# Row maxima written as float16 into the stacked queries, and the values' low part summed on TensorE

**Trace summary.** How to read it: one execution, slowest core, us unless ns; L and a number is a source line. 1 busy time by engine, 2 the same in 40 slices (tenths; PEclk the granted TensorE clock), 3 DMA queues, 4 the chain that set the end, 5 groups by cost and what they waited for, 6 DMA issues and landing times.

```text
span 195.1 us, 3131 instructions; the slowest of 8 cores (193.8 to 195.1 us)
## 1 busy us (share of the span) xinstructions
PE 150.7 (77%) x1174; PEld 82.6 (42%) x1174; DVE 159.8 (82%) x312; ACT 103.4 (53%) x141; POOL 55.3 (28%) x51
## 2 busy tenths in 40 slices
PE   4789898899599599595987849569896758476771
PEld 1245344444255346354454516233575334344330
DVE  2778977878858959899598995999968989967962
ACT  3268797908338353562546754710568665546610
POOL 6400351002403606050060423401122057444700
PEclk9999999999789969999699997999999996957576
DMA  5999799387034180643506470000000000000001
GB/s 160 218 298 319 222 144 251 115 231 199 3 108 108 31 168 19 92 127 108 108 0 129 108 131 13 3 0 0 3 0 0 0 3 2 2 3 0 0 0 54
DMA packets 5054, 16.97 MB, mean 87 GB/s; under 512 B 560, under 2 KB 816, under 8 KB 5040
## 3 DMA queue, kind: packets, MB, share of 16 engines
q1 hardware_dynamic: 5040, 16.78, 34.4%
HBM read 16.52 MB, written 0.26 MB: 86 GB/s over the span
## 4 chain that ended last, share of the span: by engine, by line
PE 43%; DVE 33%; issue 8%; DMA 6%; ACT 6%; SPq 1%; POOL 1%; DVEq 0%
PE psS L1047 12%; PE psBW L1047 11%; DMA slots<-in_w_qkv 6%; DVE qs L915 5%; DVE neg_max L908 4%; DVE w_qkv L665 3%; DVE attn L939 3%; PE psT L1061 3%; PE psS L1114 2%; PE psO L1171 2%; PE psBW L1132 1%; PE psS L1112 1%; DVE w_o L665 1%; PE psBW L1144 1%; PE psBW L1140 1%
## 5 line engine op out<-in xcount | busy, mean ns | idle before, releaser
L449 POOL TENSOR_TENSOR p_lo<-p,p_hi 128x1536 f16<-128x1536 f32 (+2 forms) x11 | 30.3, 2752 | 83.0 <-PE psO L1173 54.2
L908 DVE TENSOR_REDUCE neg_max<-psS 128x2 f32<-128x512 f32 (+1 forms) x40 | 26.0, 683 | 7.1 <-PE psS L1114 7.1
L665 DVE SCALAR_TENSOR_TENSOR w_qkv<-slots,w_qkv 128x1024 f16<-128x1024 f32 x15 | 27.7, 1846 | 1.4 <-ACT w_qkv L482 1.4
L586 ACT ACTIVATE p_hi<-psBW 128x1536 f16<-128x1536 f32 (+1 forms) x14 | 17.7, 1267 | 19.2 <-PE psBW L1144 19.0
L1047 PE MATMUL psBW<-w_qkv,xT 128*128 128x512 f16 x84 | 22.3, 414 | 0.8 <-DVE w_qkv L665 0.8
L594 ACT ACTIVATE p<-psBW 128x1536 f32<-128x1536 f32 (+1 forms) x16 | 19.8, 1235 | 0.7 <-POOL p_lo L449 0.7
L575 ACT ACTIVATE qmT<-psT 128x512 f16<-128x512 f16 (+1 forms) x16 | 7.8, 490 | 23.1 <-PE psT L1061 23.1
L482 ACT ACTIVATE w_qkv<-slots 128x1024 f16<-128x1024 f32 x15 | 15.8, 1053 | 7.9 <-DMA slots<-in_w_qkv 7.9
L1047 PE MATMUL psBW<-w_exp,xT 128*128 128x512 f16 x72 | 18.5, 398 | 0.0
L1061 PE MATMUL psT<-ident,qs 128*128 128x128 f16 x80 | 9.2, 233 | 9.2 <-DVE qs L917 5.9
L665 DVE SCALAR_TENSOR_TENSOR w_exp<-slots,w_exp 128x1024 f16<-128x1024 f32 x10 | 14.7, 1476 | 1.4 <-ACT w_exp L482 1.4
(11 more groups left out here) (190 smaller groups left out, 315.4 us busy)
## 6 DMA issues: line engine op xcount, KB each, us to landing
slots<-in_w_exp SPq DMA_DIRECT2D x16, 512.0 KB, 5.5
slots<-in_w_qkv SPq DMA_DIRECT2D x6, 512.0 KB, 9.4
slots<-in_w_o SPq DMA_DIRECT2D x4, 512.0 KB, 5.6
slots<-in_w_q SPq DMA_DIRECT2D x2, 512.0 KB, 5.0
x<-in_x SPq DMA_DIRECT2D x1, 512.0 KB, 4.7
slots<-in_w_kv SPq DMA_DIRECT2D x1, 512.0 KB, 3.7
slots<-in_bias SPq DMA_DIRECT2D x1, 256.0 KB, 6.4
slots<-in_w_b SPq DMA_DIRECT2D x1, 256.0 KB, 2.8
```

What stands on the lines that cost most here:

```text
L449: pool.tensor_tensor(low_place(x)[:, 0:w], exact_place(x)[:, 0:w], high_place(x)[:, 0:w], ALU.subtract).then_inc(s["p_lo"], 1)
L586: act.activation(high_place(x), src, ACT.Exp, scale=scale).then_inc(s["p_hi"], 1)
L665: dve.scalar_tensor_tensor(out=dst[:, 1], in0=src, scalar=WS, in1=dst[:, 0], op0=ALU.mult, op1=ALU.subtract).then_inc(s["w_lo"], 1)
L908: dve.tensor_reduce(out, src, AX.X, ALU.max, negate=True).then_inc(s["s_max"], 1)
```

**Starting point.**

| what | value |
|---|---|
| time, median of 3 (lowest, highest) | 199.8 us (199.68, 200.08) |
| span of the profiled execution, slowest core | 195.1 us |
| spans of the 8 cores | 193.8 to 195.1 us |
| busy: TensorE, VectorE, ScalarE, GpSimd | 150.7, 159.8, 103.4, 55.3 us |
| chain that ended last, by engine | TensorE 43%, VectorE 33%, issue 8%, DMA 6%, ScalarE 6% |
| of it: maxima's cast L915, maxima L908, attn L939 | 5%, 4%, 3% |
| L915, all 16 (4 or 8 elements in a partition) | 10.7 us, mean 667 ns, median 186 ns |
| L939, all 16 | 10.5 us, mean 656 ns, median 293 ns |
| L917, 8 with 8 elements and 8 with 4 | 1.6 and 1.4 us |
| L927 copy and L931 add, layer 0 | 280 and 290 ns each, 8 of each |
| L927 copy and L931 add, layer 1 | 223 and 224 ns each, 8 of each |
| layer 1's float32 exponential L594, one | 1.02 us |
| starts of GpSimd's low parts L449, layer 1 | 156.45, 160.57, 163.78, 167.90, 173.05, 176.91, 181.16 us |

**Computes.**

```python
# layer 0: attention (32 heads of 16) gated by a mixture of 8 experts; layer 1: grouped-query attention (8 key heads) gated by LoRA experts
scores = jnp.einsum('bqhd,bkhd->bhqk', xq, xk) * scale
scores = jnp.where(causal[None, None], scores, NEG_INF)
probs = jax.nn.softmax(scores.astype(jnp.float32), axis=-1)
out = jnp.einsum('bhqk,bkhd->bqhd', probs, xv).reshape(B, T, C)
return out @ wo.T
```

**Change tried.** The maxima are written by the reduction itself as float16 into the column `MAXROW` of the stacked queries, and the second column stays zero, as it was cleared. The value matmul of 33 columns (16 of the high part, a column of ones, 16 of the low part) becomes two, of 17 and of 16 columns, and the second adds into the columns of the first. VectorE's copy and add of the two parts fall away, and the division reads PSUM. TensorE's wait ahead of a group's value products is now for the division of the group before.

```diff
             def maxima(x):
...
-                        out, src = maxima_place(x)[:, 0, :], psS[:, at % 2, :].rearrange("p (h k) -> p h k", h=GROUP)
+                        out, src = q[:, 0, first:first + GROUP, MAXROW], psS[:, at % 2, :].rearrange("p (h k) -> p h k", h=GROUP)
...
-                        out = maxima_place(x)[:, QT[x.layer] - 1, PAIRS * pair:PAIRS * (pair + 1)]
+                        out = q[:, QT[x.layer] - 1, first + PAIRS * pair:first + PAIRS * (pair + 1), MAXROW]
...
                     dve.tensor_reduce(out, src, AX.X, ALU.max, negate=True).then_inc(s["s_max"], 1)
-            def max_rows(x):
...
-                dve.tensor_copy(q[:, :, at, MAXROW], top_of).then_inc(s["max_hi"], 1)
-                dve.wait_ge(s["max_hi"], x.n + 1)
-                dve.tensor_tensor(q[:, :, at, MAXROW + 1], top_of, q[:, :, at, MAXROW], ALU.subtract).then_inc(s["max_lo"], 1)
...
                 dve.wait_ge(s["pv"], n + 1)
-                dve.tensor_copy(o_sum[:, 0:w], o_ps[:, 0:w, :, HD + 1:VW]).then_inc(s["o_lo"], 1)
                 dve.reciprocal(recip[:, 0:w], o_ps[:, 0:w, :, HD]).then_inc(s["recip"], 1)
-                dve.wait_ge(s["o_lo"], n + 1)
-                dve.tensor_tensor(o_sum[:, 0:w], o_ps[:, 0:w, :, 0:HD], o_sum[:, 0:w], ALU.add).then_inc(s["o_sum"], 1)
-                dve.wait_ge(s["o_sum"], n + 1)
...
-                dve.tensor_tensor(dst, o_sum[:, 0:w], recip[:, 0:w].unsqueeze(3).broadcast_to([P, w, GROUP, HD]),
+                dve.tensor_tensor(dst, o_ps[:, 0:w, :, 0:HD], recip[:, 0:w].unsqueeze(3).broadcast_to([P, w, GROUP, HD]),
                                   ALU.mult).then_inc(s[f"attn{l}"], 1)
...
-                    pe.wait_ge(s["o_sum"], n)
+                    pe.wait_ge(s[f"attn{(n - 1) // GROUPS}"], (n - 1) % GROUPS + 1)
...
-                            pe.matmul(o_ps[:, i, h, :], high_place(x)[:, at:at + P], vs[l][:, kt, v, :], start=kt == 0, stop=False,
+                            pe.matmul(o_ps[:, i, h, :], high_place(x)[:, at:at + P], vs[l][:, kt, v, 0:HD + 1], start=kt == 0, stop=False,
                                       skip_group_check=True)
-                            last = pe.matmul(o_ps[:, i, h, 0:HD + 1], low_place(x)[:, at:at + P], vs[l][:, kt, v, 0:HD + 1], start=False,
+                            pe.matmul(o_ps[:, i, h, 0:HD], high_place(x)[:, at:at + P], vs[l][:, kt, v, HD + 1:VW], start=False, stop=False,
+                                      skip_group_check=True)
+                            last = pe.matmul(o_ps[:, i, h, :], low_place(x)[:, at:at + P], vs[l][:, kt, v, 0:HD + 1], start=False,
                                              stop=kt == t, skip_group_check=True)
...
-                        pe.wait_ge(s["max_lo"], turn(k).n + 1)
+                        pe.wait_ge(s["s_max"], maxima_before(turn(k).n + 1))
```

More of the change, by code:

```diff
@@ L123, in build @@
         qmT = sb("qmT", [P, PAIRS, SEQ], F16)
-        neg_max = sb("neg_max", [P, TILES, GROUP])
         p32 = sb("p32", [P, 4 * 512])
@@ L130, in build @@
         recip = sb("recip", [P, TILES, GROUP])
-        o_sum = sb("o_sum", [P, TILES, GROUP, HD])
         attn = [sb(f"attn{l}", [P, QT[l], P]) for l in range(2)]
@@ L155, in build @@
         tT = psT[:, :].bitcast(F16)
-        o_ps = psO[:, 0:TILES * GROUP * VW].rearrange("p (t h v) -> p t h v", t=TILES, h=GROUP)
+        o_ps = psO[:, 0:TILES * GROUP * (HD + 1)].rearrange("p (t h v) -> p t h v", t=TILES, h=GROUP)
         both = """xn bn mv var rstd xt_ps xt_hi xt_lo proj small rope v_hi v_lo qk_hi qk_again qk_lo cleared logits top top_at top_f
@@ L161, in build @@
             mid_raw chosen chosen_T chosenT ffn_bias ffn_in expert mixed resid
-            t1 q_t k_t s_ps s_max max_hi max_lo t2 qm_t st p32 p_hi p_lo p_lo_rest pv recip o_lo o_sum
+            t1 q_t k_t s_ps s_max t2 qm_t st p32 p_hi p_lo p_lo_rest pv recip
             r_bias r_exp r_first r_sel r_eg r_sum r_rec r_gate mid mid_hi mid_lo mid_ps midT delta v_ps final
@@ L891, in k_turned @@
                 dve.tensor_copy(dst[BLK:P, :, 1, :], src[BLK:P]).then_inc(s["k_t"], 1)
-            def maxima_place(x):
-                return neg_max[:] if x.layer == 0 else neg_max[:, x.group % 2:x.group % 2 + 1]
             def maxima(x):
-                at = maxima_before(x.n)
+                at, first, q = maxima_before(x.n), GROUP * x.group, qs[x.layer]
                 for j in range(score_banks(x.layer)):
@@ L902, in maxima @@
                     if x.layer == 0 and j == 0:
-                        out, src = maxima_place(x)[:, 0, :], psS[:, at % 2, :].rearrange("p (h k) -> p h k", h=GROUP)
+                        out, src = q[:, 0, first:first + GROUP, MAXROW], psS[:, at % 2, :].rearrange("p (h k) -> p h k", h=GROUP)
                     else:
                         pair = j - (x.layer == 0)
-                        out = maxima_place(x)[:, QT[x.layer] - 1, PAIRS * pair:PAIRS * (pair + 1)]
+                        out = q[:, QT[x.layer] - 1, first + PAIRS * pair:first + PAIRS * (pair + 1), MAXROW]
                         src = psS[:, (at + j) % 2, :].rearrange("p (h k) -> p h k", h=PAIRS)
                     dve.tensor_reduce(out, src, AX.X, ALU.max, negate=True).then_inc(s["s_max"], 1)
-            def max_rows(x):
-                q, top_of = qs[x.layer], maxima_place(x)
-                at = slice(GROUP * x.group, GROUP * (x.group + 1))
-                dve.wait_ge(s["s_max"], maxima_before(x.n + 1))
-                dve.tensor_copy(q[:, :, at, MAXROW], top_of).then_inc(s["max_hi"], 1)
-                dve.wait_ge(s["max_hi"], x.n + 1)
-                dve.tensor_tensor(q[:, :, at, MAXROW + 1], top_of, q[:, :, at, MAXROW], ALU.subtract).then_inc(s["max_lo"], 1)
             def outputs(x):
@@ L967, in run0 @@
                             k_turned(turn(k + 1))
-                        max_rows(turn(k))
                     for x in mine[0]:
@@ L989, in run1 @@
                 maxima(these[0])
-                max_rows(these[0])
                 for k in range(GROUPS + 1):
@@ L993, in run1 @@
                         maxima(these[k + 1])
-                        max_rows(these[k + 1])
                     if 1 < k < GROUPS:
@@ L1397, in run1 @@
                     if k < GROUPS:
-                        pe.wait_ge(s["max_lo"], these[k].n + 1)
+                        pe.wait_ge(s["s_max"], maxima_before(these[k].n + 1))
                         pe.wait_ge(s["qm_t"], these[k].n)
```

**After the run.** Faster: a run takes 11.0% less time than it did.

The kernel went from 199.9 us to 178.1 us (medians of 4 runs each), a ratio of 0.890 with a 95% interval of 0.886 to 0.894. That is 21.8 us, where 6.3 us were forecast. Runs in which one die was disturbed are left out of every ratio here, and of the time given for the values' half alone, where they were two of the four runs.

What follows compares the result with a forecast made beforehand. The prediction took layer 1 to be bound by a loop through VectorE and GpSimd. It summed 4 + 0.8 + 1.5 + 2 - 2 = 6.3 us less, 193.5 us, with 190.5 to 196.5 us in 8 of 10 cases.

Steps and rivals of the forecast that it cites:

- In layer 0 the split of weights is held instead, so that removed casts save little: Layer 0, away from the one held cast: VectorE's weight split is held behind GpSimd, so removed casts save little; no size given.
- The division reads PSUM and is not held any more: Layer 1: VectorE's division, 1.29 us beside GpSimd's low part, reads PSUM and is expected not to be held.
- One cast on the chain was held for 2.4 us, of which 1.5 us come back: Layer 0: one cast on the chain, held for 2.39 us, is removed; 1.5 us saved.
- The shorter outputs save 0.4 us in some five groups, and TensorE's added matmuls cost some 2 us on the path of layer 0: Shorter outputs save 2 us; 12 more matmuls a group in layer 0, 0.3 us each group, cost some 2 us.
- TensorE's clock: No term in the sum; only the slower case had added matmuls cost 4 us in full at a lower clock, 201 us.
- Layer 1 gives 4 us and cannot go under 3.25 us a group; the end gives 0.8 us: Layer 1: exponential and GpSimd leave 3.25 us a group, saving 4 us; at the end another held division returns 0.8 us.

**Why the prediction was wrong.**

The main cause of the outcome: in layer 0 VectorE stopped losing its operations to GpSimd's low part. Before, the low part started 0.39 us ahead of VectorE's split of weights, and the split took 3.8 us; after, the split starts 0.34 us ahead and takes 1.2 us. With 0.7 us of idle copies put ahead of the split in the changed kernel, the split was held again (3.9 us) and the kernel took 187.6 us; with the same 0.7 us put behind it, 179.6 us; without either, 178.1 us. In the kernel before, moving the split ahead of one addition, with nothing removed, gave 190.6 us, a ratio of 0.955 (0.939 to 0.971) to the kernel before.

Point by point:

- *In layer 0 the split of weights is held instead, so that removed casts save little.* This is the step that failed. It took the order of the two engines as given, though the low part led by only 0.15 to 0.4 us and the change moves both sides of that: 0.45 us of cast and subtraction ahead of the split are gone, and twelve more matmuls put the low part off by some 0.3 us. The forecast for layer 0 was 1.5 us in all; the trace shows 15.5 us. With a step as the distance between the starts of two of GpSimd's low parts in layer 0, the four steps after the first fell from 48.1 to 37.0 us.
- *The division reads PSUM and is not held any more.* Right, and worth more than thought. In layer 0 the division had run in 0.29 us before in most groups, only because the split ahead of it had waited out the low part. With only the maxima's half of the change (maxima written as float16, the outputs added and divided as before: 183.1 us) the split went through and the division was held, 2.5 us a group; with the division alone put back on SBUF in layer 0 the changed kernel took 184.1 us. So both halves of the change were needed to take VectorE out of the way.
- *One cast on the chain was held for 2.4 us, of which 1.5 us come back.* Mis-sized: the first step went from 14.0 to 10.3 us on five of the eight cores and from 12.4 to 10.3 us on the other three. The 1.6 us between the two go with the clock, 0.88 on the five cores and 1.00 on the three; where it was full before and after, 2.1 us came back. The step stayed at 13.7 to 14.1 us on seven of eight cores where the cast stayed, in the kernel before with the split moved ahead of the addition.
- *The shorter outputs save 0.4 us in some five groups, and TensorE's added matmuls cost some 2 us on the path of layer 0.* Both were sized about right for a group. With only the values' half of the change (two matmuls for one of 33 columns, no copy and add, the cast and subtraction as before: 192.8 us), in a step at full clock, TensorE's idle time fell from 2.0 to 1.6 us and its busy time rose from 8.8 to 9.1 us; the step went from 10.8 to 10.7 us. In the whole change both are hidden behind the 2.0 us a group that TensorE no longer idles. TensorE itself now sets the pace, busy for 9.00 of 9.00 us, and the added matmuls are part of that.
- *TensorE's clock* was left out of the sum. Before, the second and the fourth step stood at a granted clock of 0.86 and 0.87 and took 12.5 and 12.8 us; in the kernel with only the values' half, which idles 1.6 us a group and not 2.0 us, they stood at 1.00 and took 10.7 and 11.0 us with the split still held. So some 3.6 us of the 11.1 us that the four steps gave go with the clock, and 1.6 us of the first step on five cores. After the change it stands at 1.00 in all five steps.
- *Layer 1 gives 4 us and cannot go under 3.25 us a group; the end gives 0.8 us.* The held cast and division did vanish, but the floor was wrong: the steps are 2.2, 2.9, 2.7, 3.2, 2.7 and 3.2 us. The float32 exponential has one buffer in layer 0 but two places in layer 1, so that it overlaps GpSimd (it starts at 155.04, the low part of the group before ends at 155.60). The trace of the kernel before already had steps of 3.21 us, and of 2.47 us on six of its cores. Layer 1 gave 7.9 us. Its six steps, 24.1 to 24.7 us before, took 18.7 to 19.4 us with only the maxima's half, 18.5 to 21.7 us with only the values' half and 16.8 us with both. The end took 2.4 us back, not the other way: the last gate operation (2.03 us) and the split of the output weights (2.19 us), both with SBUF operands only, are now held behind the last low parts, and TensorE idles for 3.66 us where it idled for 1.40 us before. The clock does not account for it: on core 0 it was 0.59 in the 4 us behind this wait, and 0.50 in the same stretch before. Layer 1 and the end together are 5.5 us, near the forecast of 4.8 us by luck, as two errors cancel.

Beside the clock's part, the shares of split and division in layer 0's 15.5 us cannot be given apart: they take each other's place, as the runs show. That VectorE simply executes less explains little: three idle copies a group in the changed kernel, 5.4 us of VectorE's time in all, left the first five steps of layer 0 unchanged and cost 1.5 us in all.

**What to carry to other kernels.**

When GpSimd works on SBUF beside VectorE, list for each GpSimd operation which VectorE operation with SBUF operands is the next to start, and by what margin; a margin of some tenths of a us decides over the length of the GpSimd operation, here 3.1 us, and a change that moves either side by so much can flip it, for better or worse. If the first one in line gets through, look at the second. Operations that read one operand from PSUM went through beside GpSimd in this kernel (the division in 0.29 us, the expert's addition in 0.75 us, as without it), so small work on results is best done from PSUM, and the order of long SBUF work on VectorE is a cheap thing to try: here one exchange gave 4.5%.

**What the hardware showed.**

- A cast of 4 elements took 0.18 us alone and 1.93 us behind GpSimd, so an operation's size says nothing of how long it is held. The held one waits for all that is left of the other: 3.8 to 4.1 us for a split of 1.2 us behind a low part of 3.1 us.
- It is mutual: GpSimd's low part took 3.10 us alone, 3.84 us when the split had started 0.34 us ahead of it, and 4.14 us when it had started 0.04 us ahead.
- TensorE at 128x17 and 128x16 starts a matmul about every 26 ns: the Trainium skill, "TensorE: Matmul & The Clock Gate", section "Wait — 56ns, not 53.3ns?", has a start-to-start floor of about 25 ns however few the columns. The trace agrees: 67.89 to 67.97 us for three. So cutting a matmul of 33 columns in two cost one further start.
- In the kernel before TensorE idled four times for 1.97 to 2.04 us in steps two to five of layer 0. The lower clock followed the first and the third time (0.64 and 0.51 of full speed in the two windows of 2 us after the first), and not the second and the fourth, on all eight cores. Idle times of 1.61 to 1.68 us, with only the values' half of the change and with 0.7 us of copies put ahead of the split in the changed kernel, were followed by none in the same steps, on all eight cores. What sets the difference was not tested.
